# Gated linear attention: both halves of the keys emptied in one step, the log decays finished a step later, the norm transposes moved between decays and scores

**Profile.** How to read it: one execution, slowest core, us unless ns; L and a number is a source line. 1 busy time by engine, 2 the same in 40 slices (tenths; PEclk the granted TensorE clock), 3 DMA queues, 4 the chain that set the end, 5 groups by cost and what they waited for, 6 DMA issues and landing times. The chain is left out here.

```text
span 2146.8 us, 39395 instructions
## 1 busy us (share of the span) xinstructions
PE 1916.9 (89%) x15688; PEld 1358.4 (63%) x15701; DVE 1489.5 (69%) x2079; ACT 1222.3 (57%) x2386; POOL 843.1 (39%) x494
## 2 busy tenths in 40 slices
PE   6999999997799776899999999998599999969998
PEld 5777776453698555656666666666366666645665
DVE  4666655766899793477776777776389999964445
ACT  4333334675454475556666666664389999963222
POOL 4222223654000462023434343444588888840000
PEclk9999999998899997889999999999599999989999
DMA  2000000000000002000000000000000000014442
GB/s 75 19 19 19 19 19 3 1 1 0 2 1 1 1 1 70 13 1 2 1 1 2 2 1 1 2 2 1 1 2 2 2 2 2 2 36 109 99 96 55
DMA packets 31332, 36.91 MB, mean 17 GB/s; under 512 B 6096, under 2 KB 19568, under 8 KB 31152
## 3 DMA queue, kind: packets, MB, share of 16 engines
q1 hardware_dynamic: 31152, 34.39, 6.5%
HBM read 31.83 MB, written 2.56 MB: 16 GB/s over the span
## 5 line engine op out<-in xcount | busy, mean ns | idle before, releaser
L2175 POOL TENSOR_TENSOR b_lg<-b_lg,b_decay 128x2048 f32<-128x2048 f32 x64 | 290.7, 4543 | 52.8 <-DVE b_lg L2139 52.7
L1861 POOL TENSOR_TENSOR gl_AT<-gl_AT 128x768 f32<-128x768 f32 x64 | 130.0, 2031 | 332.9 <-DVE gl_AT L1805 332.9
L2102 ACT ACTIVATE b_lg<-b_lg,b_nm 128x256 f32<-128x256 f32 x512 | 218.5, 504 | 6.9 <-DVE b_nm L2144 6.9
L2139 DVE TENSOR_SCALAR b_lg<-ps 128x2048 f32<-128x2048 f32 x64 | 146.7, 2292 | 40.8 <-PE ps L2004 39.6
L2021 PE MATMUL ps<-eye,b_lg 128*128 128x128 f32 x1024 | 141.6, 282 | 14.7 <-ACT b_lg L2102 13.9
L2144 DVE TENSOR_REDUCE b_nm<-b_lg 128x8 f32<-128x2048 f32 x64 | 145.7, 2276 | 1.7 <-POOL b_lg L2175 1.5
L2021 PEld LDWEIGHTS ps<-eye,b_lg 128*128 128x128 f32 x1024 | 114.5, 144 | 48.2 <-ACT b_lg L2102 23.9
L163 PE MATMUL ps<-m_diag,m_g 128*128 128x128 f32 x1024 | 128.9, 287 | 17.6 <-DVE m_g L244 15.0
L244 DVE TENSOR_TENSOR_SCAN m_g<-m_du,m_a 128x1028 f32<-128x1028 f32 x64 | 140.9, 2275 | 1.4 <-PE ps L163 0.9
L163 PEld LDWEIGHTS ps<-m_diag,m_g 128*128 128x128 f32 x1024 | 123.9, 201 | 25.2 <-DVE m_g L244 12.7
L2344 ACT ACTIVATE x_a<-ps,x_b 128x512 f32<-128x512 f32 x72 | 49.6, 690 | 137.5 <-PE ps L2296 93.9
(11 more groups left out here) (381 smaller groups left out, 4823.8 us busy)
## 6 DMA issues: line engine op xcount, KB each, us to landing
x_gb<-gate_rows SPq DMA_DIRECT2D x14, 1024.0 KB, 9.9
l_w<-in_wl SPq DMA_DIRECT2D x12, 322.0 KB, 2.9
x_res<-in_x SPq DMA_DIRECT2D x8, 256.0 KB, 4.8
x_gb<-gate_rows SPq DMA_DIRECT2D x16, 128.0 KB, 3.0
out<-x_res SPq DMA_DIRECT2D x8, 256.0 KB, 2.3
x_w<-in_x_w SPq DMA_DIRECT2D x3, 576.0 KB, 5.3
l_spread<-kw_rows SPq DMA_DIRECT2D x12, 128.0 KB, 2.4
gl_bias<-in_g_bg SPq DMA_DIRECT2D x1, 512.0 KB, 5.0
```

The lines of the kernel that those rows point to most:

```text
L1861: nc.gpsimd.tensor_tensor(A[:, 0], A[:, 0], A[:, 1], ALU.add).then_inc(s_sum, 1)
L2102: ins = nc.scalar.activation(lg[:, s % LG, k // 2, k % 2], lg[:, s % LG, k // 2, k % 2], ACT.Exp, bias=nm[:, s % LG, k:k + 1])
L2139: nc.vector.tensor_scalar(lg[:, s % LG].rearrange("p g t k -> p (g t k)"), ps[:, 0:4].rearrange("p g k -> p (g k)"), -CLAMP, CLAMP, ALU.ma ...
L2175: nc.gpsimd.tensor_tensor(lg[:, s % LG].rearrange("p g t k -> p g (t k)"), lg[:, s % LG].rearrange("p g t k -> p g (t k)"), decay[:].rearr ...
```

**Old kernel.**

| what | value |
| --- | --- |
| median of three runs | 2149.55 us (2146.08 to 2151.76) |
| the profiled execution's own time | 2148.63 us |
| its span | 2146.8 us |
| TensorE busy over the span | 1916.9 us (89%) |
| VectorE | 1489.5 us (69%) |
| ScalarE | 1222.3 us (57%) |
| GpSimd | 843.1 us (39%) |
| granted TensorE clock, mean | 0.959 |

**Computes.**

```python
q1 = (x @ Wq) * scale;  k1 = x @ Wk;  v = x @ Wv
q2 = (x @ Wqa @ Wqb) * scale
k2 = softmax(x @ Wka @ Wkb)                     # over the 64 of a head
gk1 = log_sigmoid(x @ Wg1a @ Wg1b + bg1) / 16   # log decays
gk2 = log_sigmoid(x @ Wg2a @ Wg2b + bg2) / 16
# each kind: A = tril((q exp(cumsum gk)) (k exp(-cumsum gk))^T), o = A v
o = o_dense + o_sparse
o = o * rsqrt(mean(o * o) + eps) * norm_w
o = o * silu(x @ Wga @ Wgb)
y = o @ Wo            # then x = x + s * silu(y), and the layer norm of x
```

**Modification.** Three orders change; no operation is added or dropped. The transposes `xt` go from behind the scores of step 1 to between the decays and the scores of step 2. VectorE empties the second half of the keys in step 2, right behind the first, where it did so in step 3. The two log decays go from steps 2 and 3 to steps 3 and 4, behind the masks.

```diff
-        between = {5: (("y", -1, 0),), 6: (("v", 1, 0),), 7: (("v", 1, 1),)}
+        between = {2: (("xt", -2, 0),), 5: (("y", -1, 0),), 6: (("v", 1, 0),), 7: (("v", 1, 1),)}
         after = {0: (("z", 1, 0), ("z", 1, 1)),
-                 1: (("z", 1, 2), ("z", 1, 3), ("xt", -2, 0)),
+                 1: (("z", 1, 2), ("z", 1, 3)),
                  2: (("k", 1, 0), ("k", 1, 1)),
                  3: (("mT", 1, 0), ("ms", -1, 1)),
...
                     if 0 <= J + 1 < NSTEP:
                         factors(J + 1)
-                    if ahead and j == 3:
-                        key_logits(b + 1, 1)
                     if 0 <= J < NSTEP:
                         mask_scores(J)
...
                     if ahead and j == 2:
                         key_logits(b + 1, 0)
-                    if ahead and j in (2, 3):
-                        log_decay(b + 1, j - 2)
+                        key_logits(b + 1, 1)
                     if j == 4 and ahead:
                         same_expert(b + 1)
                         routed_mask(b + 1)
+                    if ahead and j in (3, 4):
+                        log_decay(b + 1, j - 3)
                     if j == 5:
                         if ahead:
                             key_sums(b + 1)
```

**After the run.** The edit saved 1.4% of the run time.

The kernel with the change takes 2118.7 us (median of four runs, 2117.54 to 2119.76) against 2148.57 us before in the same series: a ratio of 0.9857, 95% interval 0.9842 to 0.9873, that is 29.9 us less. The forecast was 24 us less; the result stands at the very lower edge of its range.

A forecast was written before the change was run, and what follows sets the result against it. The prediction took TensorE to bound the stage, with only its idle time to win: 18.0 + 10.1 = 28.1 us at most, less 4 us for new waits, so 2149.5 - 24 = 2125 us, range 2118 to 2140.

The forecast's parts named there:

- two waits of TensorE: Mean-square product waiting for the second keys, 18.0 us over 14 sequences; norm transposes waiting for decay logits, 10.1 us over 13.
- the sum: TensorE's idle time at the mean-square product and norm transposes added up: 18.0 + 10.1 = 28.1 us at most.
- The discount for new waits: Tighter steps in the stage should make some small new waits on TensorE; 4 us taken off the gain.
- The step on the keys: Mean-square product: both key halves emptied together end about 1413.2, before TensorE at 1413.96, so the 18.0 us wait goes whole.
- The way to a slower kernel: ScalarE's late transposes copy holds keys' projection about 2.5 us in 14 sequences, 35 us: 2156 us; chance of slower 0.05.

**Why the prediction was right in its direction and too small.**

**The main cause is as forecast: two waits of TensorE are gone.** In the steady part TensorE sets the pace. Each sequence it stood still twice, 1.29 us because VectorE had not yet emptied the second half of the keys' PSUM bank, and 0.78 us because VectorE had not yet emptied the decay logits. After the change neither wait is left; TensorE's idle time in a sequence fell from 2.20 to 0.13 us, the sequence from 36.73 to 34.37 us, and the kernel from 2148.57 to 2118.7 us. With the transposes moved alone a sequence took 35.93 us and the kernel 2139.4 us (2152.39 before, in that series); with the keys and the log decays moved and the transposes left, 35.17 us and 2129.85 us. The two gains, 0.80 and 1.56 us, add up to the 2.36 of the whole.

**The step that failed is the sum: its ceiling was too low.** The forecast took the idle time itself, 18.0 us and 10.1 us, as the most that could be won: 28.1 us at most. But 29.9 us were won, as the keys' wait was worth 1.56 us of a sequence, not 1.29. Matmuls overlap: the mean-square product now starts 0.25 us after the start of a pair of transposes that takes 0.41 us, and the second of its two matmuls follows the first 0.10 us sooner than before. A stall breaks that overlap: when only the log decays were moved, 0.15 us of idle were left at this place, and they cost 0.42 us against the run without any; at both lengths the cost is 0.27 us above the idle. The Trainium skill's page "TensorE: Matmul & The Clock Gate", section "Step-by-step: what each phase is for", item "NX overlap", describes such an overlap: the drain of one matmul runs under the fill of the next, and a single isolated matmul can't hide its drain. This trace agrees in direction, with that 0.27 us; what share of it is drain, no run here shows, as the load of the product's weights also ran ahead by 0.11 us without the stall and not at all with it. The surplus belongs to the place: at the transposes 0.78 us of idle cost 0.80 us. So the ceiling was 14 x 1.56 + 13 x 0.80 = 32.2 us.

**The discount for new waits was mis-sized too, and of another kind.** Four us were taken off for small new waits. In the steady part there are none: what TensorE still idles is 0.13 us a sequence, as before. The 13 distances between the output products of the first 14 sequences lost 30.7 us together, and the stage as a whole, from its first matmul to its last output product, 30.9 us. At its start, from the stage's first matmul to the first output product, it took 79.81 us before and 79.71 us after, though one keys' wait of 1.56 us went there: about 1.5 us were given back, not 4. Together that is 32.2 - 1.5 = 30.7 us for the stage in the two traces; the medians of the kernel differ by 29.9 us. The profile prints more, as the routed decay products waited 3.5 us for the key softmax in the first two sequences, 0.8 us before. That is no price: at the first of the two the softmax was ready 22.4 us after the stage's first matmul in both kernels, and TensorE, freed of 1.13 us of another wait, only came sooner. At the second the softmax was 1.0 us later, since the second log decay now stands nearer to the key sums on VectorE, but a wait of 0.93 us for a mask had gone just before. What did cost time is the granted clock behind the first of them:

```profile
922.96 1.46 PE L1546 MATMUL ps<-gl_Ds,xn 128*128 128x256 f32 x4 [2.08 <-POOL gl_k L1865]
```

```profile
923.57:926.98 3.41, 3.41 (x9) 1.80 (x7) 1.02 (x2) 0.87 (x2) 0.00 (x0) 0.50 0.00 0
```

Behind that wait of 2.08 us the clock stood at 0.50, 1.2 GHz, in the stretch shown, and the matmuls there took about twice as long; in the kernel before it was 1.00 from 923.22 us on. With the keys and the log decays moved and the transposes left, the wait was 1.47 us, the clock stayed at 1.00, 2.4 GHz, and the same matmuls took 1.7 us less; that kernel reached its first output product after 78.01 us. With the log decays moved alone there were 2.07 us of waiting and the clock fell in the same way. Each kernel was traced once, so whether every execution shows this stays open.

**The step on the keys gave the credit to the wrong half.** The forecast said that with both halves emptied together the wait goes whole, and of the log decays only that they fit later. With the keys emptied in one step alone the kernel took 2145.3 us and a sequence 36.16 us: the wait at the mean squares went, but VectorE's way from one mask to the next was as long as before, 5.71 us against 5.72, as the log decay still stood in it; the output product then waited 0.51 us for GpSimd, whose add of the two kinds had to wait for that mask. With the log decays moved alone, the keys still in two steps, that way took 4.58 us, the kernel 2133.79 us and a sequence 35.59 us. So 1.14 of the 1.56 us come with the log decay out of the way by itself, 0.57 with the keys in one step by itself, and the two are different ways to the same wait, so they don't add up.

**The way to a slower kernel did not occur.** The feared wait, priced at 35 us, was that of the keys' projection for ScalarE's copy of the transposes. In the kernel after, the copy ends 0.32 us before the projection starts, and the transposes moved alone show no new wait there. The margin is small all the same.

**What to carry to other kernels.**

Where the pacing engine waits for another engine's in-order queue, look for work in that queue which stands before the awaited step and which nobody needs yet, and move it back: here that brought 1.14 us a sequence, and doing the awaited step sooner 0.57, because that left the queue as long up to the next result that somebody did need. Price a short repeated stall by the distance between starts with and without it, not by the idle time that the profile prints.

**What the runs showed of the hardware.**

GpSimd's add of 128x768 takes 1.82 us as a median, but about 2.73 us in 15 of its 64 runs, in every one of the six kernels that were traced. Just these 15 start while VectorE's log decay, whose two inputs both lie in SBUF, is running, and none of the other 49 overlaps one; they take 0.91 us longer. In the kernel after:

```profile
1422.61 1.21 DVE L1753 SCALAR_TENSOR_TENSOR xn<-xn,gl_ab 128x1024 f32<-128x1024 f32 x1
...
1422.77 2.74 POOL L1860 TENSOR_TENSOR gl_AT<-gl_AT 128x768 f32<-128x768 f32 x1 [7.09 <-DVE gl_AT L1805]
```

The Trainium skill's page "SBUF — State Buffer", section "Who interferes with whom", names the mechanism: the two engines share a pair of ports as an exclusive lock. The other direction shows in the first sequence of the kernel after:

```profile
920.78 1.90 POOL L1865 TENSOR_TENSOR gl_k<-gl_k,gl_ksum 128x1024 f32<-128x1024 f32 x1 [86.03 <-DVE gl_ksum L1770]
...
921.28 1.48 DVE L1792 TENSOR_SCALAR gl_qk<-gl_qk,gl_ec 128x128 f32<-128x128 f32 x1
```

VectorE's product takes 1.48 us here and 0.34 to 0.35 us elsewhere, and ends at 922.76, 0.08 us behind GpSimd's. The one other exception, 0.50 us at 1444.17, also ends 0.08 us behind an operation of GpSimd. Both directions agree with a lock; no run here separates the two engines' work to prove it. It did not decide the result, as both kernels have it. With the keys emptied in one step and the log decays left where they were, the long add lies on the way to the output product's wait, and its extra 0.91 us is more than the 0.51 us waited there; no run shows that kernel without it.
